# The low halves of the gate in a recurrent tower: from Pool to VectorE

## The edit

VectorE computes the gate's low halves, two subtractions a step, between its split of `h` and its update of `X`. Pool's two are left out, and Pool goes from the bias directly to the power and the conv's low halves. The semaphores that stand for the gate's low halves are the same, and VectorE now waits for the gate's high half and, from the fourth step, for the output product that last read the buffer.

```diff
-            def low_gate(i):
-                p = i % 2
-                pl.wait_ge(s["ac_sghi"], i + 1)
-                if i >= 3:
-                    pl.wait_ge(s["pe_o"], 2 * (i - 2))
-                hi, lo = sghi[:, i % 3], sglo[:, i % 3]
-                pl.tensor_tensor(lo, sig[:, 0, :], hi[:, 0, :].bitcast(F32), ALU.subtract).then_inc(s["dv_sglo"], 1)
-                pl.wait_ge(s["dv_sglo"], 2 * i + 1)
-                pl.tensor_tensor(hi[DB:P, 1, :], sig[0:DB, 1, :], hi[0:DB, 1, :].bitcast(F32), ALU.subtract).then_inc(s["dv_sglo"], 1)
-                pl.wait_ge(s["dv_sglo"], 2 * i + 2)
...
                 if i:
-                    low_gate(i)
                     pool_rs(i + 2)
-                    low_conv(i)
-                else:
-                    low_conv(i)
-                    low_gate(i)
+                low_conv(i)
...
                 if i <= STEPS:
                     dve_hlo(dv, i + 1)
+                if i < STEPS:
+                    dv.wait_ge(s["ac_sghi"], i + 1)
+                    if i >= 3:
+                        dv.wait_ge(s["pe_o"], 2 * (i - 2))
+                    split(dv, "dv_sglo", sghi[:, i % 3], sglo[:, i % 3], sig)
```

## What the kernel has to compute

```python
B, S, D, L, K = 8, 256, 192, 4, 4
x = embedding[tokens] + pos_enc
for l in range(L):
    h = layernorm(x) * g + b
    u, v = split(h @ Win.T + bi)
    uc = causal_depthwise_conv(u, cw, K) + cb
    delta = softplus(uc @ wd.T + bd)
    Bm, Cm = uc @ wB.T + bB, uc @ wC.T + bC
    state_t = state_{t-1} * exp(-delta_t) + uc_t * Bm_t
    y = sum(state * Cm, axis=-1)
    x = x + (y * sigmoid(v)) @ wo.T + bo
```

## Where the time went without the edit

| what | value |
|---|---|
| median of 3 runs | 752.47 us (746.87 to 753.63) |
| profiled execution: time, span | 752.75 us, 751.0 us |
| TensorE matmul, busy | 644.9 us (86%) |
| VectorE, busy | 482.1 us (64%) |
| ScalarE, busy | 399.0 us (53%) |
| Pool, busy | 307.4 us (41%) |

### One profiled run, no edit

One profiled execution on the slowest core, in us unless ns is written; L12 is line 12 of the kernel. 1 busy time (PEld: TensorE's weight loads), 2 busy tenths in 40 slices (PEclk: granted clock), 3 DMA queues, 4 the chain that ended last, 5 costly groups with the idle time before them and its releaser, 6 DMA issues.

```text
span 751.0 us, 11259 instructions
## 1 busy us (share of the span) xinstructions
PE 644.9 (86%) x3918; PEld 542.8 (72%) x3918; DVE 482.1 (64%) x1072; ACT 399.0 (53%) x960; POOL 307.4 (41%) x256
## 2 busy tenths in 40 slices
PE   0469999999999999997767786887998899999995
PEld 0347777777777877786667776647776799999992
DVE  6598898999899899875764645354466233332333
ACT  1865766677667767456655886453465222222320
POOL 7686567666766675435745222121000011111110
PEclk9976998999899989889998999995699799999998
DMA  5700001000000000000001100235000299999952
GB/s 120 161 0 2 7 21 32 12 27 1 32 12 7 0 1 1 0 1 1 0 1 28 37 1 0 78 112 231 1 2 0 92 267 323 313 328 297 332 175 94
DMA packets 24024, 59.17 MB, mean 79 GB/s; under 512 B 5792, under 2 KB 12960, under 8 KB 23968
## 3 DMA queue, kind: packets, MB, share of 16 engines
q1 hardware_dynamic: 19616, 53.69, 22.3%
q0 software_dynamic: 4352, 4.77, 3.1%
HBM read 53.68 MB, written 1.57 MB: 74 GB/s over the span
## 4 chain that ended last, share of the span: by engine, by line
PE 70%; DVE 12%; issue 6%; ACT 5%; POOL 3%; DMA 2%; SPq 0%; DVEq 0%; ACTq 0%; POOLq 0%
PE mm L174 22%; PE mm L1731 8%; PE op L174 6%; PE op L1749 6%; PE tp L942 5%; PE mm L1737 5%; DVE hs L845 2%; PE op L1717 2%; PE tp L892 2%; PE op L1719 2%; PE mm L1677 1%; PE mm L1699 1%; DMA X<-emb,tok 1%; DVE uc L796 1%; DVE sl2T L1566 1%
## 5 line engine op out<-in xcount | busy, mean ns | idle before, releaser
L1360 POOL DMA_DIRECT2D oall<-osb x32 | 22.2, 695 | 199.5 <-DVE osb L1579 197.6
L1587 DVE SCALAR_TENSOR_TENSOR ac<-mm,b1b,gl 128x128 f32<-128x128 f32 x128 | 36.0, 344 | 93.9 <-ACT gl L1457 93.9
L796 DVE SCALAR_TENSOR_TENSOR uc<-u,pc,uc 128x512 f32<-128x512 f32 x96 | 85.2, 947 | 11.6 <-ACT uc L517 11.6
L1457 ACT ACTIVATE gl<-mm,b1b 128x128 f32<-128x128 f32 x128 | 36.6, 368 | 97.6 <-PE mm L1737 97.5
L174 PE MATMUL mm<-uchi,whi_z 128*128 128x512 f32 (+1 forms) x160 | 78.2, 489 | 3.1 <-ACT dec L560 3.1
L174 PE MATMUL mm<-uchi,wlo_z 128*128 128x512 f32 (+1 forms) x160 | 75.7, 473 | 0.0
L1731 PE MATMUL mm<-sl2T,w1b 128*128 128x128 f32 x512 | 64.1, 280 | 1.5 <-DVE sl2T L1566 1.5
L1731 PEld LDWEIGHTS mm<-sl2T,w1b 128*128 128x128 f32 x512 | 62.8, 196 | 2.0 <-DVE sl2T L1566 1.9
L373 ACT ACTIVATE xn<-X,nb,rs 128x192 f32<-128x192 f32 x80 | 37.3, 537 | 49.9 <-DVE nb L596 49.9
L280 POOL TENSOR_TENSOR sglo<-sig,sghi 128x512 fp32r<-128x512 f32 x16 | 28.2, 1763 | 58.3 <-ACT sghi L533 58.2
L1749 PE MATMUL op<-w2b,ac 128*128 128x192 f32 x256 | 50.2, 339 | 0.2 <-DVE ac L1587 0.2
(11 more groups left out here) (276 smaller groups left out, 1743.4 us busy)
## 6 DMA issues: line engine op xcount, KB each, us to landing
w1b<-w SPq DMA_DIRECT2D x32, 768.0 KB, 8.4
w2b<-w SPq DMA_DIRECT2D x32, 384.0 KB, 4.7
wsl<-wsl SPq DMA_DIRECT2D x8, 576.0 KB, 4.3
b2b<-b SPq DMA_DIRECT2D x32, 96.0 KB, 6.6
oall<-osb POOLq DMA_DIRECT2D x32, 96.0 KB, 7.2
wst_z<-wz SPq DMA_DIRECT2D x4, 576.0 KB, 4.5
wst_u<-wu SPq DMA_DIRECT2D x4, 384.0 KB, 3.4
out<-X SPq DMA_DIRECT2D x8, 192.0 KB, 1.9
```

The costliest lines, as they stand in the source:

```text
L796: dv.scalar_tensor_tensor(out=o, in0=u[r, p, h, :, k:k + S], scalar=pc[r, l, h, W1 + k - 1:W1 + k], in1=o, op0=ALU.mult, op1=ALU.add).then ...
L1457: ac.activation(gl[:, n % 2, c, :], MM[2 * (n % 2) + 1][:, c * P:(c + 1) * P], ACT.Gelu_apprx_tanh, bias=b1b[:, k, HID // P + c:HID // P + ...
L1587: dv.scalar_tensor_tensor(out=ac2[:, n % 2, c, :], in0=MM[2 * (n % 2)][:, c * P:(c + 1) * P], scalar=b1b[:, k, c:c + 1], in1=gl[:, n % 2, ...
```

## Measured

Change in run time: +1.2%.

The changed kernel takes 757.58 us (median of 4 runs, 756.10 to 760.91) against 750.03 us for the kernel before on the same occasion (median of 4, 746.87 to 753.63). The ratio is 1.0122, with a 95% interval of 1.0084 to 1.016: slower, by about 1%.

What follows compares the result with a forecast made beforehand. The prediction took the tower's steps as one ring with little slack through VectorE, Pool and ScalarE. 1.36 - 0.97 = 0.39 us a step, 5.9 us over fifteen steps, about 5 after absorption, gave 757.5 us, between 751 and 763.

Steps and rivals of the forecast that it cites:

- a stretch of 0.97 us: Second half of h's split on VectorE, beside Pool's first gate subtraction: 1655 ns falls to 684, 0.97 us a step back.
- 0.39 us a step: Tower step: 1.36 us of subtractions added on VectorE less 0.97 us given back makes each step 0.39 us later.
- one overlap in the timeline: Step read: split's second half began at 214.50, ended only after Pool's instruction at 215.62; read as turns at a shared port.
- the place ahead of the statistics: VectorE between first tap and nb: almost no gaps, so time added before X's statistics is paid every step unless a wait absorbs it.
- one ring: Tower's 16 steps: conv taps, h split, X, statistics, Pool's power, nb, ScalarE's normalize and first tap form one ring, little slack.
- The sum: Tower: fifteen steps at 0.39 us net make 5.9 us; about 5 us after some is absorbed.
- the discount from 5.9 to 5 us: Tower total: a part of the 5.9 us may be absorbed, leaving about 5 us.
- slower by over 1%: Whole kernel: outcome slower by over 1%, chance 0.35.
- no change (0.57): Whole kernel: outcome within 1%, chance 0.57.

## Looking back

### Why the prediction was right

**The main cause.** The change puts two subtractions of 0.69 and 0.685 us on VectorE in each of the tower's 16 steps, between the conv and the statistics of X, and takes away a stretch of 0.97 us that Pool's subtraction caused in the one beside it, in 13 of the steps. Each step ends later by the difference. The forecast for this was 0.39 us a step; the traces have 0.43 us in each of nine steps of the tower's later part, all of which had the stretch before, and 5.33 us at the last scan (323.91 us before, 329.24 after). The whole kernel went from 750.03 to 757.58 us. Both terms of the difference are shown apart from one another: with the two subtractions on VectorE and Pool's first one kept as well, these nine steps took 19.27 us each against 17.90 before, 1.37 us for 1.38 us of work; without Pool's they took 18.33, 0.94 us back for 0.97 us of stretch. A lower clock of TensorE is not the cause: the four runs of the change were granted 0.906 to 0.914 of full speed, the 23 runs of the kernel before beside the experiments 0.900 to 0.918.

**The number.** That 757.5 us met 757.58 so closely is luck. The forecast added 5 us to a median of 752.47 us from three runs; on the occasion of the comparison four runs gave 750.03, and the difference was 7.55 us. One error of 2.4 us and one of 2.5 us cancelled.

**The stretch comes from Pool's instruction.** The prediction read it off one overlap in the timeline. Shown: with Pool's work gone, the second half of h's split falls from 1655 to 685 ns at the median; with one subtraction put back on Pool alone, beside all of VectorE's new work, it is 1649 ns again, and the kernel takes 772.01 us, 14.4 us more than the changed one. The Trainium skill has the rule in "SBUF — State Buffer", section "Who interferes with whom": a VectorE instruction with two inputs in SBUF contends with a GpSimd instruction (Pool's) that reads SBUF; the ports that they share are an exclusive lock, and the order of issue decides which of the two blocks. The trace agrees: both inputs of h's split lie in SBUF, and in the step of before its second half began behind Pool's and ended at 216.16 us, 0.54 us after Pool's, which ended at 215.62. The same section of the Trainium skill says that a VectorE instruction with at most one SBUF input, outside the modes that use both pairs of ports, does not contend. The trace agrees there too: the update of X, with one input in PSUM, took 406 to 419 ns in all its 64 instructions before, when Pool's second subtraction ran beside it, and 406 to 419 ns after.

**More work counts as well.** One subtraction more of 0.69 us on VectorE in each step made the changed kernel 11.5 us slower, for 16 x 0.69 = 11.1 us of work. That is the sum; in the nine later steps of its trace the cost was 0.54 us each.

**Whether the place matters is not settled.** The prediction tied the cost to the place ahead of the statistics. The same two subtractions at the end of the step, behind hc, where VectorE otherwise waits for ScalarE's first tap, with a second buffer for the sigmoid, gave 751.33 us against 751.15 for the kernel before (ratio 1.0018, 0.9984 to 1.0052), about 1% less than the change. But in its trace the nine later steps took 18.34 us each, as with the change (18.33), without a wait for the first tap: the moved work filled it, and a collision with Pool's addition of the bias stretched the second subtraction to 2.2 us. So in that trace the place did not make the steps shorter, the sum of VectorE's work is not ruled out as their limit, and the gain of the medians, at a granted clock of 0.913 to 0.929, is not explained.

**What the prediction had too simple: one ring.** It held that VectorE's ring sets every step. The traces point to two, almost as long as one another: VectorE's with Pool and ScalarE, and TensorE's products with the scan and hc. In the kernel before, the chain of waits ran through TensorE's, with the conv not on it; in the changed one it runs through VectorE's for much of the tower. With Pool's gate cut to one column and nothing put on VectorE, 13 stretches of 0.95 to 1.11 us, 13.1 us together, went, but the kernel fell only from 748.34 to 743.39 us, while VectorE's waits for TensorE at inp rose from 6.9 to 17.3 us. So the stretch taken from VectorE was worth about 5.0 of 13.1 us there (7.1 us by the ratio of 0.9905), a smaller collision of nb included, and time added to VectorE was worth all of it; a change that does both need not be a plain difference. It came near one, as I read it, because VectorE's ring is the longer one once the work is added, and the stretch is then taken from that ring: 14.4 us between the kernel with both and the change.

**Terms that were off, without moving the verdict.** The sum gave the stretch back in 15 steps; the trace of before has it in 13. The steps without it are the first, third and fourth, and the work added in the first steps was mostly absorbed, more than the discount from 5.9 to 5 us allowed for: by the fifth scan six steps had added 8.3 us and three stretches, 3.0 us together, had gone, but that scan came only 0.66 us later. From there on nothing was absorbed. Against that, nb met more of Pool's conv subtraction (1138 ns at the median in place of 886). The chance of slower by over 1% stood at 0.35, less than that of no change (0.57); the ratio of 1.0122 lies just beyond that line, and its interval reaches under it.

**What stays open.** The tower explains 5.3 us in the two traces, and these differ by 3.6 us in all (752.75 and 756.38 us), the medians by 7.5 us. Against the tower's loss, one stage behind it gave back 3.2 us: it took 59.8 us before at a granted clock of 0.87 and 56.6 us after at 0.93. Runs of one kernel spread widely (746.70 to 755.27 us for the kernel before in one set of 13, at granted clocks of 0.900 to 0.918); how much of the difference of the medians the clock behind the tower gives or takes can't be told from one trace of each. Nor is it known what absorbed the added work in the first steps.

### What to carry to other kernels

Before work is moved from Pool to VectorE, look at what the move releases as well as at what it adds: an instruction of VectorE beside Pool's that takes more than its least duration is time to be had back, and the difference of both is what the step pays: here 1.38 us added less 0.97 us, 0.43 us measured. Count the steps that have the stretch; here it was 13 of 16. A place in VectorE's order where it waits is not free room: behind hc the two subtractions needed a second buffer for the tile they read (772.92 us without it, 751.33 with it), and ran into Pool's next instruction. Where two rings are nearly as long, time added can count in full and time removed only in part, so price the two directions separately.

### What was not expected of the hardware

A VectorE instruction blocked by Pool's shows no wait in the trace; its own duration grows (685 to 1655 ns, with no idle time in front of it, for the second half of h's split). The smallest had the worst ratio: nb, 128 x 4 elements, took 146 ns at least and 1138 ns at the median in the changed kernel, and ended with Pool's subtraction beside it. It goes the other way too: Pool's conv subtraction of 64 x 512 elements, issued just behind the start of VectorE's scan (2.29 us), took 3226 ns at the median in the kernel before, and 1302 ns at its least.
